# Loading the group matrix first on ScalarE's queue in a pre-normalised convolution block

## What was changed

The load of the group matrix goes from behind the two quarters of x on ScalarE's queue to ahead of them. Nothing else differs.

```diff
         @block.scalar
         def _(act):
+            act.dma_start(g_sb[:, :], gavg).then_inc(gavg_in, 16)
             load_images(act, 1)
             load_images(act, 3)
-            act.dma_start(g_sb[:, :], gavg).then_inc(gavg_in, 16)
 
             act.wait_ge(gavg_in, 16)
             nc.scalar.activation(warm[:, 0:1], g_sb[:, 0:1], ACT.Sqrt)
```

## The program it belongs to

```python
def _gn(v, G=32, eps=1e-05):
    B_, C_, H_, W_ = v.shape
    g = v.reshape(B_, G, C_ // G, H_, W_)
    m = jnp.mean(g, axis=(2, 3, 4), keepdims=True)
    s = jnp.var(g, axis=(2, 3, 4), keepdims=True)
    return ((g - m) / jnp.sqrt(s + eps)).reshape(v.shape)

# x: (8, 128, 16, 16) float32
# block 1: Q, K from 4x4 averages of gn(x); softmax(Q K^T / sqrt(128)) @ Vsum, repeated over each patch
x = x + attention(_gn(x))
# block 2
fused = conv1x1(_gn(x), w_in, b_in)
pwa, abc = first_channels(fused), rest(fused)
dw0, dw1, dw2 = depthwise_conv7x7(abc)       # 32, 64 and 128 channels
h = pwa * dw0
h = conv1x1(h, pw0_w, pw0_b) * dw1
h = conv1x1(h, pw1_w, pw1_b) * dw2
x = x + conv1x1(h, w_out, b_out)
```

## The kernel as it stood

| what | value |
|---|---|
| time, median of two executions | 75.33 us |
| time of the profiled execution | 71.5 us |
| span of the profiled execution | 69.7 us |
| TensorE matmul busy | 53.8 us (77%), 915 instructions |
| VectorE busy | 30.6 us (44%) |
| ScalarE busy | 17.9 us (26%) |
| DMA | 13.03 MB, mean 187 GB/s |
| share of the chain that ended last: TensorE | 51% |
| the same: VectorE | 18% |
| the same: DMA | 15%, of it `g_sb` 6%, `cin` 4%, `dw` 6% |

### Its profile

One profiled execution on the slowest core, in us unless ns is written; L12 is line 12 of the kernel. 1 busy time (PEld: TensorE's weight loads), 2 busy tenths in 40 slices (PEclk: granted clock), 3 DMA queues, 4 the chain that ended last, 5 costly groups with the idle time before them and its releaser, 6 DMA issues.

```text
span 69.7 us, 2129 instructions
## 1 busy us (share of the span) xinstructions
PE 53.8 (77%) x915; PEld 40.2 (58%) x915; DVE 30.6 (44%) x89; ACT 17.9 (26%) x36; POOL 17.2 (25%) x31
## 2 busy tenths in 40 slices
PE   0004997487968999689949786979999999999920
PEld 0004986375865354189938675867339994338800
DVE  0069329779869900002320221494585222039950
ACT  0601005629010688802320222221002222002400
POOL 1059200000000099604985543760000000000000
PEclk9999999999999999999999999999999999999999
DMA  0891897999999980344578677677563133300395
GB/s 0 267 357 21 268 353 251 383 418 424 399 407 407 401 333 24 93 99 98 152 123 141 140 152 109 129 153 145 116 133 69 36 86 104 80 4 0 113 317 172
DMA packets 10840, 13.03 MB, mean 187 GB/s; under 512 B 1232, under 2 KB 8528, under 8 KB 10832
## 3 DMA queue, kind: packets, MB, share of 16 engines
q1 hardware_dynamic: 9240, 11.20, 53.3%
q0 software_dynamic: 768, 1.06, 6.6%
q10 hardware_dynamic: 824, 0.66, 2.9%
HBM read 8.18 MB, written 1.05 MB: 132 GB/s over the span
## 4 chain that ended last, share of the span: by engine, by line
PE 51%; DVE 18%; DMA 15%; issue 6%; ACT 2%; ACTq 1%; SPq 1%; DVEq 0%
PE bank L573 31%; DMA g_sb<-in_gavg 6%; DMA dw<-cout 6%; PE bank L502 5%; PE bank L582 5%; DVE dw L486 5%; PE bank L546 4%; DMA cin<-abcA 4%; DVE x L493 2%; PE bank L542 2%; DVE cout L463 2%; ACTq L237 1%; DVE sums L375 1%; SPq L255 1%; ACT abcA L322 1%
## 5 line engine op out<-in xcount | busy, mean ns | idle before, releaser
L573 PE MATMUL bank<-cin,toep 64*64 64x120 f32 (+3 forms) x784 | 21.4, 259 | 3.7 <-DVE cout L463 1.5
L573 PEld LDWEIGHTS bank<-cin,toep 64*64 64x64 f32 x784 | 19.9, 132 | 6.5 <-issue 6.4
L463 DVE TENSOR_SCALAR cout<-bank,e_sb 128x128 f32<-128x128 f32 x14 | 4.9, 349 | 22.7 <-PE bank L573 22.7
L502 PE MATMUL bank<-g_sb 128*128 128x128 f32 x54 | 9.2, 319 | 6.2 <-DMA g_sb<-in_gavg 6.2
L502 PEld LDWEIGHTS bank<-g_sb 128*128 128x128 f32 x54 | 8.1, 226 | 6.2 <-DMA g_sb<-in_gavg 6.2
L224 POOL DMA_DIRECT2D dw<-cout x16 | 9.6, 605 | 7.8 <-ACT cout L332 7.3
L332 ACT ACTIVATE cout<-bank,e_sb 128x128 f32<-128x128 f32 x14 | 5.2, 368 | 23.1 <-PE bank L573 23.1
L486 DVE SCALAR_TENSOR_TENSOR dw<-bank,e_sb,dw 128x256 f32<-128x256 f32 x8 | 3.2, 477 | 4.1 <-DMA dw<-cout 4.1
L357 DVE BATCH_NORM_STATS2 st<-x_sb 128x6 f32<-128x256 f32 x8 | 2.8, 414 | 4.2 <-DMA x_sb<-in_x 4.2
L283 POOL TENSOR_SCALAR ob<-o_sb,e_sb 128x128 f32<-128x128 f32 x1 | 0.4, 368 | 17.0 <-DVE x1n L456 17.0
L287 POOL TENSOR_TENSOR x<-x_sb,ob 128x512 f32<-128x512 f32 x4 | 4.1, 1057 | 0.1
(11 more groups left out here) (89 smaller groups left out, 43.3 us busy)
## 6 DMA issues: line engine op xcount, KB each, us to landing
toep<-in_taps SPq DMA_DIRECT2D x14, 448.0 KB, 9.6
dw<-cout POOLq DMA_DIRECT2D x16, 64.0 KB, 4.2
cin<-abcB SPq DMA_DIRECT2D x16, 64.0 KB
out<-x SPq DMA_DIRECT2D x4, 256.0 KB, 2.2
cin<-abcA SPq DMA_DIRECT2D x12, 64.0 KB
dw<-cout SPq DMA_DIRECT2D x11, 64.0 KB
x_sb<-in_x SPq DMA_DIRECT2D x2, 256.0 KB, 3.9
x_sb<-in_x ACTq DMA_DIRECT2D x2, 256.0 KB, 4.2
```

Source lines behind the costliest of these rows:

```text
L463: nc.vector.tensor_scalar(cout[:, r * T + i, :], conv_bank(r, i)[:, 0:BW], conv_bias(r, i), None, ALU.add).then_inc(conv_dve, 1)
L502: mm(unread[:, 0:C], gavg, gavg, start=True, stop=True)
L573: ins = mm(dst, toep[rows, r, j, kx, :], src, start=(kx == TAP_ORDER[0]), stop=(kx == TAP_ORDER[-1]))
```

## Forecast, written ahead of the run

It took the first 10 us as bound by the g_sb load and the warming behind it. Mean 2.0 us earlier, less 0 to 0.3 us for the square root and the taps' tail, leaves some 1.7 us: 73.6 us, between 72.8 and 75.0.

## On the chip

The edit cost 2.5% of the run time.

The changed kernel took 75.52 us (median of 27 executions, 72.75 to 79.8; one more on record took 72.03 us) where the kernel before took 74.77 us (median of 26, 71.28 to 78.17 but for one of 188.92 us), 1.010 by medians. The ratio of the changed kernel to the one before is 1.025, with a 95% interval of 1.0148 to 1.0353: slower, though the interval leaves open whether by more than 2%. The ratio compares undisturbed executions alone and so is not that of the two medians; executions of either kernel differ by several per cent from one to the next.

What follows compares the result with a forecast made beforehand.

Steps and rivals of the forecast that it cites:

- What bounds the beginning: First 10 us: load of g_sb, landing at 6.16 us, and warming to 9.13 us hold up the mean; statistics complete at 6.98.
- The statistics at 7.1 to 7.2 us: Before the mean: quarters 1 and 3 of x wait for 64 KB and one issue; mean starts about 7.15, 2.0 us earlier.
- The first square root waiting for the early weights: In the chain: e_sb, issued later, lands at about 9.2 us, the square root wants it at 9.25; costs 0 to 0.3 us.
- The inputs of the convolution (cin) meeting the tail of the tap loads: Before the convolution: cin, issued 1.9 us earlier behind taps that die out by 26.6 us, gets back some 1.7 us.
- The convolution and all behind it move by that: From the convolution to the end: everything comes earlier by what cin gets back, some 1.7 us.
- the strongest way to the other side: After the warming: about 1 us of waiting lowers TensorE's clock, no gain on the taps, later x adds 0.2 us: 75.6 us.
- outcomes within 2%: Whole kernel: time within 2% of the kernel before, chance 0.40; faster by over 2% had 0.57, slower 0.03.

## Review

### Why the prediction was wrong

The main cause: the matrix came earlier, and the warming matmuls with it, but the statistics did not, and the serial chain behind them ran at the lower level of TensorE's clock. In the profiled execution TensorE finished its warming at 6.76 us, stood idle for 0.81 us, and the clock stayed low until about 21 us. The chain from the mean (the first matmul over the statistics) to the first normalised image took 14.82 us instead of 11.93 us, 2.89 us more, against 1.55 us won at its start. Most of the difference sits in the warming matmuls that stand between the steps of the chain: at the lower level they made up 7.42 us of this stretch, before 0.67 us. With three warming matmuls more at the start, which closed the gap and made the burst longer, under the same loads, the stretch took from 8.15 to 20.07 us, 11.92 us, and the ratio to the kernel before went from 1.025 (1.0148 to 1.0353) to 0.985 (0.9736 to 0.9958).

Over all eight traces this stretch follows the level of the clock. It took 11.92 to 11.93 us in the four in which the clock was up by 10 to 12 us, 13.63 us in the one in which it rose at about 18 us, and 14.82 to 14.93 us in the three in which it was low until about 21 us or later. Both orders of the loads stand among the first four and among the last three.

**What bounds the beginning: right.** The prediction said that the load of the group matrix and the warming behind it hold up the mean, and they did. The forecast of 3 to 4 us for its landing and 6 to 7 us for the end of the warming came out at 3.8 and 6.76 us.

**The statistics at 7.1 to 7.2 us: mis-sized.** They were complete at 7.53 us, because VectorE waited 0.71 us for the second quarter of x. The gain at the mean was 1.55 us, not 2.0 us.

**The first square root waiting for the early weights: did not happen.** It ran at 10.48 us and waited for the variance matmul.

**The inputs of the convolution (cin) meeting the tail of the tap loads ahead of them on the queue: mechanism supported, not reached by this change.** After the change cin was issued 1.34 us later than before, when the taps were through. With the gap filled it was issued 0.99 us earlier and landed 0.55 us earlier, so that 0.44 us of the lead was lost there. The prediction had put this loss at about 0.2 us of a lead of 1.9 us, which was too small.

**The step that failed** is "The convolution and all behind it move by that": it moved the whole chain by the gain at its start and so took the chain's own 11.93 us as fixed. They hold only while TensorE is at its upper level; at the lower one the stretch took 14.82 us. The sum had no term for the level. The prediction did name, as the strongest way to the other side, that a wait of about 1 us after the warming lets the clock fall and slows the chain: 75.6 us. That comes near to what happened, but the clock did not fall; it had not risen yet, for the first twelve instructions took 244 ns each, as in the kernel before. And 75.6 us beside 75.33 us belongs to the outcomes within 2%, which had 0.40; only 0.03 was left for slower by more. That 75.52 us was measured is partly luck, since the kernel before took 74.77 us in the same comparison and not 75.33 us. The rows could have said more: 244 ns at the start and 112 ns for each of a group of six later in the chain showed that the kernel began at the lower level and that this chain needed the upper one.

**Why one trace before and one after is not the whole of it.** With the new loads but TensorE held until the last quarter of x, the burst of six ran from 6.29 us without a break, as before the change, and the clock rose only at about 18 us; there it took 74.74 us beside 73.27 us. So an unbroken burst of six does not raise the clock early for sure, and the kernel before, whose trace shows an early rise, may miss it in other executions. The page "TensorE: Matmul & The Clock Gate" of the Trainium skill (Part 1: The HAM clock gate) says that the window in which TensorE's activity is watched runs freely and does not start with the kernel, and that the moment of the rise therefore varies by half a microsecond from run to run. The two traces differ by far more, by 10 us in one and about 18 us in the other after the same burst, so that they agree with a moment that varies and not with that figure.

It stays open, then, whether the gap of 0.81 us kept the clock low in the changed kernel or whether a burst of six is often too short, with a gap or without: no run had a long burst with a gap behind it, and how often each kernel rises early was not measured. It is also open how much of the ratio of 1.025 comes from this chain. Of 28 executions of the changed kernel 20 had a mean granted clock below 1.0, with a median of 76.6 us; the other eight took 72.03 to 74.79 us, with a median of 73.6 us. Of the 14 executions of the kernel before that ran beside the experiments, the six at 0.999 or 1.0 took 72.25 to 74.81 us, with a median of 73.4 us. Much of the spread thus goes with falls of the clock that the granted clock does show, and these come later than the chain in the two traces that show one (from 40 us on in the run with three more warming matmuls, from 55 us on in one without the early burst).

**The opposite test.** In the kernel before, with x first as ever, an added wait that broke the work for 0.61 us ahead of the mean brought 78.06 us beside 73.27 us, with matmuls of the lower level at 21 us. The same wait with nine warming matmuls in place of six, so that the engine worked through it, brought 74.77 us beside 76.27 us, although the mean came 0.66 us later still. The late x is thus not needed for such a loss, and the time of the wait does not explain it.

### What to carry to other kernels

When a serial chain hangs on small matmuls, count the level of TensorE's clock as a stage of its own: before moving work ahead, see whether the engine will be idle between the warming and the first real matmul, and lengthen the warming to reach it; in the three traces with nine warming matmuls and no break the clock was up by 10 to 12 us. Matmuls put between the steps to keep the engine busy stand in front of the next step, and at the lower level they can become the chain themselves, as the 7.42 us here did; whether fewer of them would have cost less was not tried. An earlier start can cost more than it brings: here 1.55 us against 2.89 us. Judge such a change by many executions, since the same unbroken burst was followed by either outcome in two traces.

### What the runs showed of the hardware that was not expected

The granted clock of the page read 1.00 over stretches in which the same 128x128 matmul took 421 ns and over stretches in which it took 275 ns; it did not show the low level at the start of a span. In the run with three more warming matmuls it did show a fall in the middle (0.66 between 40 and 50 us). For the first part of a kernel, durations of one form of matmul were the better witness.

A small gap went with a long low stretch: after 0.61 us of idle TensorE in the kernel before, with 2.93 us of matmuls ahead of it, the clock was still low at 21.48 us, though the engine was busy for most of the time between. That the gap alone did this is not shown.

The longer burst of nine behind the last quarter of x gave four executions between 72.44 and 73.3 us, all at a mean granted clock of 1.0, beside 72.66 to 83.91 us for the kernel before. Four are few, and whether the narrow spread lasts was not tried; nor was why the clock fell in the convolution in some executions.
